# Cross-attention in a decoder layer: steps in another order, units of maxima in twos, first loads reordered

## The diff under test

The order of the products becomes all keys, the queries of the first tile, values, the other queries. Units of the first block follow the values by `UNITS_AFTER`. SyncE loads the mask and the bias of the keys first, and the first stack in three portions: keys, then each half of the queries. In the steps, the sums come right behind the values, both units of a step stand at its end, and the transpose of a block's maxima comes one step later, behind the first two units of the next block.

```diff
-    PRODUCTS = ([("k", t, h) for t in range(3) for h in range(NG)] + [("q", 0, h) for h in range(NG)]
-                + [("k", 3, h) for h in range(NG)] + [("v", i, 0) for i in range(KB)]
-                + [("q", t, h) for t in range(1, NTILE) for h in range(NG)])
+    PRODUCTS = ([("k", t, h) for t in range(NTILE) for h in range(NG)] + [("q", 0, h) for h in range(NG)]
+                + [("v", i, 0) for i in range(KB)] + [("q", t, h) for t in range(1, NTILE) for h in range(NG)])
+    UNITS_AFTER = (0, 0, 3, 3, 3, 3, 2, 2)
...
+        def turned_at(n):
+            return [g for g in range(1, NHALF) if n == KB * g - 4]
...                                                       # SyncE
-            stores(range(8))
-            load_first_stack()
-            stores(range(8, 11))
+            stores(range(6))
+            load_first_keys()
+            stores(range(6, 9))
+            load_first_queries(0, first_in)
+            stores(range(9, 10))
+            load_first_queries(1, second_in)
+            stores(range(10, 11))
...                                                       # VectorE
-            normalised(1)
-            keys(range(3, 6))
+            keys(range(3, 4))
+            normalised(1)
+            keys(range(4, 6))
             set_mask_rows(0)
-            keys(range(8, 10))
+            keys(range(6, 8))
...                                                       # VectorE, in the steps
+                for of in turned_at(n):
+                    maxima_by_rows(of)
                 for of, u in units_at(n):
-                    if u == 0 and of > 1:
-                        maxima_by_rows(of - 1)
                     maximum(of, u)
...                                                       # ScalarE
-            high_parts(range(6))
-            for u in range(NG * TT):
...
-            queries((6, 7))
-            high_parts(range(8, 10))
+            high_parts(range(5))
+            transposed(range(TT))
+            high_parts(range(5, 6))
+            transposed(range(TT, NG * TT))
+            high_parts(range(6, 8))
+            act.wait_ge(others_in, 32)
+            queries((8, 9))
...                                                       # TensorE: score_rows, maxima_transposed
-                    wait(pe, mt_evac, g)
+                if u == (0 if g == 1 else 2):
+                    wait(pe, mt_evac, min(g, NHALF))
...
+                if 0 < g < NHALF - 1:
+                    pe.wait_ge(c_max, UNITS * (g + 1) + 1)
...                                                       # TensorE
-            pe.wait_ge(consts_set, 4)
-            products(range(6))
-            transposes(range(NG * TT))
-            products(range(6, 10))
+            products(range(6))
+            pe.wait_ge(consts_set, 4)
+            transposes(range(TT))
+            products(range(6, 7))
+            transposes(range(TT, NG * TT))
+            products(range(7, 10))
+            u = 0
             for i in range(KB):
                 products(range(10 + i, 11 + i))
-                score_rows(0, 2 * i)
-                score_rows(0, 2 * i + 1)
+                for _ in range(UNITS_AFTER[i]):
+                    score_rows(0, u)
+                    u += 1
...
             for n in range(KB * NHALF):
...
                 if n + 1 < KB * NHALF:
                     scores(n + 1, range(HT // 2))
-                for of in units[:first]:
-                    score_rows(*of)
                 if n:
                     values(*divmod(n - 1, KB))
+                if n % 2 and n > 1:
+                    sums((n - 3) // 2)
+                for g in turned_at(n):
+                    maxima_transposed(g)
                 if n + 1 < KB * NHALF:
                     scores(n + 1, range(HT // 2, HT))
-                for g in turn:
-                    if g not in done:
-                        maxima_transposed(g)
-                for g, u in units[first:]:
-                    if u == 0 and g - 1 in turned:
-                        maxima_transposed(g - 1)
-                        done.append(g - 1)
+                for g, u in units_at(n):
                     score_rows(g, u)
-                if n % 2 and n > 1:
-                    sums((n - 3) // 2)
```

More of the change, by code:

```diff
@@ L841, in cross_attention @@
         rows_set = [sem(f"rows_set{i}") for i in range(STACKS)]
-        consts_in, x_in, m_in = sem("consts_in"), [sem(f"x_in{g}") for g in range(NG)], sem("m_in")
+        consts_in, others_in, x_in, m_in = sem("consts_in"), sem("others_in"), [sem(f"x_in{g}") for g in range(NG)], sem("m_in")
         stats_set, ln_chain, rstd_set, xn_set = sem("stats_set"), sem("ln_chain"), sem("rstd_set"), sem("xn_set")
@@ L888, in stores, with load_first_keys, load_first_queries @@
                                      ).then_inc(qk_out[j % 4], 16)
[L890 to L900, removed]
+            def load_first_keys():
+                for h in range(NG):
+                    stored(sp, JOBS.index(("k", 0, h)))
+                for i, (_, k) in enumerate(stacked):
+                    at = slice(i * DK, (i + 1) * DK)
+                    sp.dma_start(ks[0][at, :, :].bitcast(F32), rows(k, 0)).then_inc(first_in, 16)
+            def load_first_queries(half, loaded):
+                stored(sp, JOBS.index(("q", 0, half)))
+                n = slice(half * QH, (half + 1) * QH)
+                for i, (q, _) in enumerate(stacked):
+                    at = slice(i * DK, (i + 1) * DK)
+                    sp.dma_start(qs[0][at, :, n].bitcast(F32), rows(q, 0)[:, :, n]).then_inc(loaded, 16)
             def load_stack(t):
@@ L925, in store @@
                              ).then_inc(ctx_stored[half], 16)
+            sp.dma_start(mask_i[:, :], mask[0, :].unsqueeze(0).broadcast_to([P, S])).then_inc(m_in, 16)
+            sp.dma_start(bk_s[:, :], bk).then_inc(consts_in, 16)
             for g in range(NG):
@@ L929, in _ @@
                              ).then_inc(x_in[g], 16)
-            for of, from_ in ((bk_s, bk), (bq_s, bq), (bv_s, bv.unsqueeze(0).broadcast_to([P, DIM]))):
-                sp.dma_start(of[:, :], from_).then_inc(consts_in, 16)
-            sp.dma_start(mask_i[:, :], mask[0, :].unsqueeze(0).broadcast_to([P, S])).then_inc(m_in, 16)
-            stores(range(8))
-            load_first_stack()
-            stores(range(8, 11))
+            for of, from_ in ((bq_s, bq), (bv_s, bv.unsqueeze(0).broadcast_to([P, DIM]))):
+                sp.dma_start(of[:, :], from_).then_inc(others_in, 16)
+            stores(range(6))
[5 more added lines that the diff above has]
+            stores(range(10, 11))
             sp.wait_ge(rows_set[0], 2)
@@ L990, in _ @@
             ones_rows(0, rstd_set, 2)
-            low_parts(range(3, 10))
+            low_parts(range(3, 8))
+            low_parts(range(8, 10))
             ones_rows(1, lo_set, 10)
@@ L1089, in _ @@
             dve.tensor_scalar(mask_f[:, :], mask_i[:, :], 0.0, None, ALU.not_equal).then_inc(mask_set, 1)
-            dve.wait_ge(consts_in, 48)
+            dve.wait_ge(consts_in, 16)
             dve.wait_ge(mask_set, 1)
@@ L1097, in _ @@
             moments_set(1)
+            keys(range(3, 4))
             normalised(1)
-            keys(range(3, 6))
+            keys(range(4, 6))
             set_mask_rows(0)
-            keys(range(8, 10))
+            keys(range(6, 8))
+            dve.wait_ge(others_in, 32)
+            u = 0
             for i in range(KB):
                 values(10 + i)
-                maximum(0, 2 * i)
-                maximum(0, 2 * i + 1)
+                for _ in range(UNITS_AFTER[i]):
+                    maximum(0, u)
+                    u += 1
             parts_of_maxima(0)
@@ L1120, in _ @@
                         parts_of_maxima(of)
-                        if of == NHALF - 1:
-                            maxima_by_rows(of)
                 if 3 <= i < 3 + PARTS and g:
@@ L1152, in weighted, with transposed @@
                 act.activation(raw[:, g % 2, :], ps_ctx[:, :], ACT.Copy).then_inc(raw_set, 1)
-            act.wait_ge(consts_in, 48)
-            high_parts(range(6))
-            for u in range(NG * TT):
[L1157 to L1160, removed]
-            queries((6, 7))
-            high_parts(range(8, 10))
+            def transposed(tiles):
+                for u in tiles:
+                    act.wait_ge(xt_mm, u + 1)
+                    act.activation(xnt[:, :, u * P:(u + 1) * P],
+                                   ps_max[u // 2 % 2][:, u % 2, :].rearrange("p (t n) -> p t n", t=KT), ACT.Copy
+                                   ).then_inc(xt_set, 1)
+            high_parts(range(5))
[5 more added lines that the diff above has]
+            queries((8, 9))
             queries(range(10 + KB, len(PRODUCTS)))
@@ L1288, in _ @@
             scores(0, range(HT))
-            done = []
             for n in range(KB * NHALF):
[L1291 to L1295, removed]
                 if n + 1 < KB * NHALF:
```

(16 more changed lines are left out.)

## The computation

```python
def _L0_xattn_ref(q, k, v, mask, ...):        # q: layer norm of x; k, v: the context; 16 heads of 32
    qh, kh, vh = proj(q, W_q, b_q), proj(k, W_k, b_k), proj(v, W_v, b_v)
    scores = jnp.einsum('bhqd,bhkd->bhqk', qh, kh) / jnp.sqrt(jnp.float32(D_K))
    scores = jnp.where(mask[:, None, None, :] == 0, NEG_INF, scores)
    attn = jax.nn.softmax(scores, axis=-1)
    context = jnp.einsum('bhqk,bhkd->bhqd', attn, vh)
    return context.transpose(0, 2, 1, 3).reshape(B, S, D_MODEL) @ W_o.T + b_o
```

## The kernel as it stood

| | |
|---|---|
| median of three executions | 1068.01 us (1067.71 to 1068.8) |
| the profiled execution's own time | 1067.42 us |
| its span, slowest core (core 1) | 1065.6 us |
| spans of the eight cores | 1049.0 to 1065.6 us |
| PE busy | 905.3 us (85%) |
| DVE busy | 606.0 us (57%) |
| ACT busy | 345.4 us (32%) |
| POOL busy | 371.9 us (35%) |
| granted PE clock, core 1 | 0.929 |

### Its profile

The page is one execution under the profiler, slowest core; times in us unless marked ns, Lnnn a source line. Parts: engine busy times, 40 slices in busy tenths (PEclk is TensorE's granted clock), DMA queues, the critical chain, the costliest instruction groups (busy, mean ns, idle before and its releaser), DMA issues. The chain is left out here.

```text
span 1065.6 us, 15396 instructions; the slowest of 8 cores (1049.0 to 1065.6 us)
## 1 busy us (share of the span) xinstructions
PE 905.3 (85%) x6060; PEld 492.4 (46%) x6060; DVE 606.0 (57%) x959; ACT 345.4 (32%) x607; POOL 371.9 (35%) x212
## 2 busy tenths in 40 slices
PE   4999996788888767599889888988944895999997
PEld 3777884555555334355334333333213542444443
DVE  7334104887887064365667777677112609887761
ACT  2332222343333003004445445445622133323221
POOL 4022103445454044203355456445742102442120
PEclk9999998899999898799889899898977896999999
DMA  7011006300001233607204206000009639999901
GB/s 212 20 60 40 21 1 187 113 22 22 22 22 42 70 118 112 145 1 179 61 2 88 48 7 129 12 2 12 11 24 275 238 133 303 339 349 341 367 31 40
DMA packets 32360, 112.39 MB, mean 105 GB/s; under 512 B 7520, under 2 KB 9952, under 8 KB 30240
## 3 DMA queue, kind: packets, MB, share of 16 engines
q1 hardware_dynamic: 32288, 111.40, 34.0%
HBM read 97.63 MB, written 13.76 MB: 105 GB/s over the span
## 5 line engine op out<-in xcount | busy, mean ns | idle before, releaser
L1060 DVE TENSOR_REDUCE c_neg_max<-c_ps_max 128x1 f32<-128x1024 f32 x128 | 154.3, 1218 | 86.6 <-PE c_ps_max L1237 86.4
L1171 ACT ACTIVATE c_pt<-c_ps_s 128x512 f32<-128x512 f32 x256 | 139.1, 595 | 136.1 <-PE c_ps_s L1214 133.3
L1000 POOL TENSOR_TENSOR c_pt_pair<-c_pt 128x2048 f32<-128x2048 f32 x32 | 146.1, 4566 | 105.8 <-ACT c_pt L1171 105.8
L1679 PE MATMUL f_bank<-xnt,f_w 128*128 128x512 f32 x256 | 115.0, 604 | 10.6 <-DVE f_w L1616 10.6
L1214 PE MATMUL c_ps_s<-c_qs,c_ks 100*128 100x512 f32 x256 | 105.5, 476 | 3.9 <-ACT c_pt L1171 3.0
L1237 PE MATMUL c_ps_max<-c_ks,c_qs 98*128 98x512 f32 x256 | 89.0, 443 | 16.5 <-DMA c_ks<-k_lo 14.2
L1214 PEld LDWEIGHTS c_ps_s<-c_qs,c_ks 100*128 100x128 f32 x256 | 42.6, 196 | 112.0 <-ACT c_pt L1171 92.0
L1679 PEld LDWEIGHTS f_bank<-xnt,f_w 128*128 128x128 f32 x256 | 49.6, 194 | 73.0 <-issue 72.3
L295 PE MATMUL t_bank<-t_xnt_hi,t_w_hi 128*128 128x512 f32 x192 | 77.0, 401 | 3.6 <-DVE kq L241 2.1
L295 PE MATMUL t_bank<-t_xnt_lo,t_w_hi 128*128 128x512 f32 x192 | 76.4, 398 | 0.0
L295 PE MATMUL t_bank<-t_xnt_hi,t_w_lo 128*128 128x512 f32 x192 | 76.3, 397 | 0.0
(11 more groups left out here) (197 smaller groups left out, 1473.8 us busy)
## 6 DMA issues: line engine op xcount, KB each, us to landing
early<-in_tw SPq DMA_DIRECT2D x9, 3456.0 KB, 34.3
f_tw_s<-in_tw SPq DMA_DIRECT2D x7, 3456.0 KB, 37.0
t_stage<-in_wqkv SPq DMA_DIRECT2D x12, 512.0 KB, 4.2
c_ks<-k_hi SPq DMA_DIRECT2D x8, 512.0 KB, 9.8
c_qs<-q_hi SPq DMA_DIRECT2D x6, 512.0 KB, 10.4
t_xin<-in_x SPq DMA_DIRECT2D x4, 512.0 KB, 7.5
a_xs<-in_x SPq DMA_DIRECT2D x8, 256.0 KB, 2.8
a_wo_s<-in_wo SPq DMA_DIRECT2D x8, 256.0 KB, 7.2
```

The costliest lines, as they stand in the source:

```text
L1000: pool.tensor_tensor(pt_pair[:, n % 2, :, :], pt[:, (i - 1) % 4, :, :], pt[:, i % 4, :, :], ALU.add).then_inc(pair_set, 1)
L1060: dve.tensor_reduce(neg_max[:, u:u + 1], ps_max[u % 2][:, :, :].rearrange("p t n -> p (t n)"), AX.X, ALU.max, negate=True).then_inc(c_max, 1)
L1171: act.activation(pt[:, i % 4, h, :], ps_s[h % 2][:, :], ACT.Exp, scale=SCALE).then_inc(exp_set, 1)
L1679: i = pe.matmul(bank[4 + GPB * (f % 2) + h][:, :], w[:, f % SPLIT, t * P:(t + 1) * P], xnt[:, t, h * GT:(h + 1) * GT], start=t == 0, stop= ...
```

## Timing with the edit

Faster: a run takes 3.6% less time than it did.

The changed kernel takes 0.9639 of the time before (95% interval 0.9599 to 0.9679), 3.6% less: of 1068.01 us that is about 1029.5 us. The ratio leaves out executions in which one die ran at a lower clock than the other, among them two of the changed kernel's five (1098 and 1100 us). The forecast was 1024, 1008 to 1044. The profiled execution took 1030.5 us; core 1 is again its slowest, with 1028.7 us where it had 1065.6.

What follows compares the result with a forecast made beforehand. The prediction took TensorE to bound the attention stage. Turns 27 us, the stage's start 14 us and pairs of steps 3 us sum to 44 us off 1068.01 us: 1024 us, between 1008 and 1044.

Steps and rivals of the forecast that it cites:

- the shorter pair of steps: In the steps: values beside sums and units in twos may give 0.1 us a pair, 3 us in all.
- the turns: Between blocks of maxima: a turn costs about 6.6 us; 5.5 us saved at each of five, 27 us.
- the start: At the attention stage's start: TensorE loses 4.8, 13.4 and 11.3 us to waits; half of 29.5 us saved, 14 us.
- the loads: At turns after which a new stack is first read: its load sets the time, two waits together 2.9 us, nothing gained.
- the overrun that the forecast named: Units in threes overrun VectorE; part of the slower case that eats the whole gain and 5 us more.
- The forecast's strongest way to the other side: Units in threes overrun VectorE, scores without units between wait for ScalarE every step: gain lost, 1073 us; slower had chance 0.05.

## Afterwards

### Why the prediction was nearly right

The forecast was 44 us less; 38.6 us were measured, inside the range. Its mechanism was right, but its terms were mis-sized, and that the sum still came near is in part luck: the shorter pair of steps brought four times what was forecast, and the turns, the start and the loads brought less.

**The main cause is the removed wait of TensorE at the turn from one block of maxima to the next, with the lower clock behind it, and beside it the shorter pair of steps.** With only the transpose of a block's maxima put back ahead of the next block's units, the changed kernel took 0.9822 of the time before instead of 0.9639, 19.5 us of the 38.6 (some 6 us either way), and the 64 steps took 277.8 us instead of 259.8, as medians over the eight cores. The forecast said that a turn costs 6.6 us, that 5.5 us of it go, five times, 27 us; the 18.0 us between those medians are what the turns were worth. TensorE's wait ahead of the transpose fell from 18.9 us in seven to 3.5 us in four. By pairs measured over two, the first turn's cost fell from 6.2 us (37.67 less four times 7.86) to 1.6 us (29.96 less four times 7.10), so 4.7 us rather than 5.5; with the transpose put back, a period without a load wait is 34.3 us on average instead of 30.1, so 4.1 us a turn.

Less than half of that is waiting. Before, the waits at the first turn were 2.70 and 0.57 us; after, 0.89 and 0.47 us. Most of the rest is TensorE's clock. Windows from the first transpose on, before and after the change (columns: window, us, busy us of PE, PEld, DVE, ACT and POOL with instructions, PE clock, DMA share, GB/s):

```profile
515.60:521.00 5.40, 4.74 (x14) 1.97 (x15) 2.67 (x4) 0.00 (x0) 0.00 (x0) 0.50 0.03 9
```

```profile
507.90:513.00 5.10, 4.56 (x27) 2.15 (x28) 3.59 (x4) 2.17 (x4) 3.30 (x1) 1.00 0.02 6
```

Behind the wait of 2.7 us the granted clock was 0.50, that is 1.2 GHz, for 5.4 us; 4.7 us of work at half the clock make, as an estimate, 2.4 us lost. Behind the wait of 0.9 us it stayed at 1.00, 2.4 GHz, at three of the four turns that have this wait. At the fourth it was 0.73 on average (608.0 to 613.3 us).

**The term that failed most was the pair of steps: 0.1 us forecast, 3 us in all; 0.76 us measured.** A step computes scores, two units (two matmuls each, whose maxima VectorE reduces) and values, and every second one the sums of two steps. Over the 16 pairs of the four periods without a load wait alone 0.76 us make 12 us. The forecast took values beside sums and units in twos for a small saving between matmuls. The runs show two parts. With sums moved away from the values again a pair took 7.40 us instead of 7.10, and the ratio rose to 0.9704. With units apart again it took 8.04 us, and the ratio rose to 0.9821. Two units cost 0.91 us together and one alone 0.55 us. Both together between two halves of scores give ScalarE the time for its exponentials; behind one unit the scores waited for ScalarE and took 0.73 us where others took 0.57. The forecast looked at the idle time, which was small, and not at the start-to-start time of each group, where the saving lay.

**The turns at which a stack is first read were forecast at nothing gained; on core 1, the slowest, they lost 3.5 us.** The load wait went from 1.3 and 1.6 us to 7.2 and 6.1 us: the load was held by a store of SyncE that stood ahead of it, so a quicker TensorE only reached the wait sooner, as the forecast said. The two periods with a load wait went from 76.3 to 79.7 us together on this core. On six of the other seven cores they took 37.5 to 38.3 us each, where such periods took 37.6 to 38.4 before, so there the forecast was right. With the load issued ahead of the store, the load waits went on all cores, and the time fell by another 10.8 us.

Behind a load wait the clock is at its lower level too, as it was behind the same turns before (0.50 from 592.8 to 596.8 us). The changed kernel, regular steps and the stretch behind the first load wait (columns as above):

```profile
518.70:525.80 7.10, 7.10 (x44) 3.42 (x40) 4.76 (x5) 4.87 (x10) 4.54 (x2) 1.00 0.01 2
573.00:577.50 4.50, 4.50 (x14) 1.98 (x14) 3.21 (x3) 1.08 (x2) 0.00 (x0) 0.50 0.00 0
```

**At the start of the stage half of 29.5 us was forecast, 14 us; 10.2 us came.** The three waits summed here were 4.8 us for GpSimd's identity matrix, 13.4 us for ScalarE's copies and 11.3 us for the first stack's load. The 4.8 us did not go: the first products began at 365.61 instead of 365.89 us, at the barrier of all engines that opens the stage, and the identity itself had held TensorE for at most 0.9 us. The wait at the first transposes, for the copies, fell by 8.8 us and that for the first load by 5.1 us. The units of the first block now follow four of the products of values in threes, which brought 3.4 us of waits for VectorE, the overrun that the forecast named. SyncE waited up to 8.6 us for a store of the first queries to land before it could read them back, 2.7 us before the change. The DMA engines were 0.90 to 1.02 busy from 408 to 416 us, with the keys' load under way that was issued 8 us ahead of this store, and 0.47 at most around the same stores before; that the load slowed the store is likely and was not tried.

**The forecast's strongest way to the other side was real, but small.** It said that scores without units between them would wait for ScalarE at every step. That is what happens where no units are left, in the last pairs: they take 7.1 us (711.29 to 718.35) where they took 6.5 us (756.72 to 763.23), and with only the sums moved back to the step's end they take 6.4 to 6.6 us. Of TensorE's 14 waits for ScalarE in the steps, 11 stand there, from 706 us on, and three at the first scores.

The kernel with only the new steps, the start as before, took 0.9761, so the steps bring about two thirds of the gain and the start the rest. What single pieces cost when put back (the transpose ahead of the units 19.5 us, the two units of a step apart 19.4, the sums at the step's end 6.9) adds up to more than the steps' gain, because the pieces need each other: with the sums in their new place and units apart, a pair took 8.04 us, more than the 7.86 before the change.

### What to carry to other kernels

Measure a chain of small matmul groups by the time from start to start, not by idle time: a group that follows its own kind is cheaper, and what stands between two uses of a bank decides whether its reader has time. Where a wait for a reduction holds the engine in front, put work of the next block ahead of it; the wait's price includes the lower clock behind it, here nearly as much as the wait itself. Then look at what the quicker engine meets next; here it was a load that stood in its queue behind a store it did not need.

### What the runs showed of the hardware

Values and sums use TensorE in 128 by 32 pieces, scores and units in 128 columns. Values followed by values' own shape (sums) free TensorE after 0.89 us, followed by scores after 1.00 us. The Trainium skill says in "TensorEngine Tiling (Array Packing)", section "Key Properties", that changing the tiling mode drains TensorE; the 0.11 us here agree with that.

VectorE's normalisation of four tiles takes 2.86 us, and 9.40 us when GpSimd fills rows at the same time. Changed kernel, first VectorE, then GpSimd:

```profile
379.87 2.86 DVE L1040 TENSOR_SCALAR c_xin<-c_xin,c_mean,c_rstd 128x512 f32<-128x512 f32 x4 [0.46 <-POOL c_rstd L975]
...
387.80 9.40 DVE L1040 TENSOR_SCALAR c_xin<-c_xin,c_mean,c_rstd 128x512 f32<-128x512 f32 x4 [0.46 <-POOL c_rstd L975]
```

```profile
387.82 3.51 POOL L969 MEMSET c_qs<- 4x4096 f32 x1
391.27 3.79 POOL L970 MEMSET c_ks<- 4x4096 f32 x1
```

The two fills end 7.2 us after they began, and VectorE's four operations need 6.5 us more than alone. The first two of them end at 391.61 and 395.35 us, 0.3 us behind the ends of the two fills (391.33 and 395.06). The Trainium skill tells in "SBUF — State Buffer", section "SBUF: two separate sides", of a port pair that GpSimd shares with VectorE operations in a two-port mode: one holds it for its whole instruction, and the other blocks. The ends 0.3 us behind each fill agree. What TensorE still waits for at its first transposes, 4.6 us, stands behind these operations: ahead of its copies ScalarE waits 9.9 us for VectorE's next result.
